# Edge weights of a graph kernel: plain scatters with marked repeats in place of accumulating scatters

## The edit

Scatters no longer accumulate. Eight may be in flight in place of four. So that no address is written twice, VectorE finds repeats during attention: it compares each edge's key with those of the 64 edges before it in the sorted order, in four pieces of 403 columns, eight tiles for each piece (`find_repeats`, called once per chunk in the first 32 of 49 tiles). Edges that repeat an earlier one get an address outside of the matrix, and up to eight of them per partition and piece are noted. GpSimd's scatters wait for the marks of their piece (`marked`). Behind attention's scatters GpSimd gathers address and weight of the noted repeats (64 small gathers), and at the end of dense-out it adds them with 32 accumulating scatters, in pairs, each pair after the one before has landed. `SHARES` changes: no scatters in `n0`, `t0`, `q` nor behind `out`. During dense-in VectorE also tests that the edges are sorted and that no piece had more than eight repeats; the last general loop is entered fully if the test fails. In the count stage the addresses are stored in DRAM, and the last 64 edges of the partition before are loaded beside each row.

The diff, cut. Left out: tile and semaphore declarations, the test's evaluation (7 small VectorE operations in `judge`), and the replacement of `c.bad`, `c.columns_i` and `c.tiles_i` by the last layer's own ones.

```diff
+LANES = 8
+BACK = 64
+RANKS = 8
+SPARES = PIECES * RANKS
+MARK_TILES = 8
+PADS = P * ROW - EDGES
+AWAY, SPARE = 63 << 20, 62 << 20
...
-SHARES = {"build": 0, "n0": 16, "t0": 5, "q": 7, "attention": 706, "a0": 5, "v": 7, "o": 7, "b0": 5, "n1": 17, "h1": 11,
-          "in": 414, "a1": 5, "p1": 7, "p2": 7, "b1": 5, "n2": 17, "h2": 11, "out": 250, "a2": 5, "p3": 7, "bn1": 14, "p4": 7,
-          "bn2": 14, "b2": 5, "n3": 58}
+SHARES = {"attention": 720, "a0": 7, "v": 10, "o": 10, "b0": 7, "n1": 23, "h1": 16, "in": 540, "a1": 7, "p1": 10, "p2": 10,
+          "b1": 7, "n2": 23, "h2": 16, "out": 206}
...
-def scatter_weights(nc, c, pool, stage):
+def scatter_weights(nc, c, pool, stage, marked=None):
 
     names = list(SHARES)
+    if stage not in names:
+        return
     first = sum(SHARES[k] for k in names[:names.index(stage)])
     for n in range(first, first + SHARES[stage]):
-        j = n // PIECES + PER_PIECE * (n % PIECES)
-        if n >= PIECES:
-            pool.wait_ge(c.landed[n % PIECES], 16 * (n // PIECES))
-        nc.gpsimd.indirect_dma_start(c.dense_weights[:, :], bass.IndirectOffsetOnAxis(ap=c.place[:, j:j + 1], axis=0),
-                                     c.weight[:, j:j + 1], None, compute_op=ALU.add).then_inc(c.landed[n % PIECES], 16)
+        if marked is not None and n % PER_PIECE == 0:
+            pool.wait_ge(marked, n // PER_PIECE + 1)
+        if n >= LANES:
+            pool.wait_ge(c.landed[n % LANES], 16 * (n // LANES))
+        nc.gpsimd.indirect_dma_start(c.dense_weights[:, :], bass.IndirectOffsetOnAxis(ap=c.place[:, n:n + 1], axis=0),
+                                     c.weight[:, n:n + 1], None).then_inc(c.landed[n % LANES], 16)
+
+
+def gather_repeats(nc, c, pool, marked):
+
+    places, weights = c.place_table[:].rearrange("(n o) -> n o", o=1), c.edge_weight[:].rearrange("(n o) -> n o", o=1)
+    pool.wait_ge(marked, PIECES)
+    for k in range(PIECES * RANKS):
+        nc.gpsimd.indirect_dma_start(c.repeat_place[:, k:k + 1], None, places,
+                                     bass.IndirectOffsetOnAxis(ap=c.repeat_at[:, k:k + 1], axis=0)).then_inc(c.repeats_read, 16)
+        nc.gpsimd.indirect_dma_start(c.repeat_weight[:, k:k + 1], None, weights,
+                                     bass.IndirectOffsetOnAxis(ap=c.repeat_from[:, k:k + 1], axis=0)).then_inc(c.repeats_read, 16)
+
+
+def add_repeats(nc, c, pool):
+
+    for k in range(LANES):
+        pool.wait_ge(c.landed[k], 16 * len(range(k, ROW, LANES)))
+    pool.wait_ge(c.repeats_read, 32 * PIECES * RANKS)
+    n = 0
+    for r in range(RANKS):
+        for pair in ((0, 2), (1, 3)):
+            if n:
+                pool.wait_ge(c.repeats_added, 16 * n)
+            for k in pair:
+                at = k * RANKS + r
+                nc.gpsimd.indirect_dma_start(c.dense_weights[:, :], bass.IndirectOffsetOnAxis(ap=c.repeat_place[:, at:at + 1], axis=0),
+                                             c.repeat_weight[:, at:at + 1], None, compute_op=ALU.add).then_inc(c.repeats_added, 16)
+                n += 1
...
-            for k in range(PIECES):
-                eng.wait_ge(c.landed[k], 16 * PER_PIECE)
+            for k in range(LANES):
+                eng.wait_ge(c.landed[k], 16 * len(range(k, ROW, LANES)))
+            eng.wait_ge(c.repeats_added, 16 * PIECES * RANKS)
...
+                nc.gpsimd.memset(c.edges_back, -P * 8192).then_inc(back_cleared, 1)
+                nc.gpsimd.iota(spare_i, [[1, SPARES]], base=0, channel_multiplier=SPARES).then_inc(spares_numbered, 1)
                 for t in range(HI + 1):
                     if t >= ZEROS_AT_ONCE:
                         pool.wait_ge(c.zeroed[t % ZEROS_AT_ONCE], 16 * (t // ZEROS_AT_ONCE))
                     zero_weights(pool, c, t)
                 for k in range(ZEROS_AT_ONCE):
                     pool.wait_ge(c.zeroed[k], 16 * len(range(k, HI + 1, ZEROS_AT_ONCE)))
-                scatter_weights(nc, c, pool, "build")
...
+                sp.dma_start(c.place_table[0:P * ROW].rearrange("(p c) -> p c", c=ROW), c.place[:, :]).then_inc(back_loaded, 16)
+                sp.wait_ge(spares_made, 1)
+                sp.dma_start(c.place_table[P * ROW:].rearrange("(p c) -> p c", c=SPARES), spare_places).then_inc(back_loaded, 16)
+                sp.wait_ge(back_cleared, 1)
+                sp.dma_start(c.edges_back[1:P, :], c.packed[ROW - BACK:P * ROW - BACK].rearrange("(p c) -> p c", c=ROW)[:, 0:BACK]
+                             ).then_inc(back_loaded, 16)
...
+                dve.wait_ge(spares_numbered, 1)
+                nc.vector.tensor_scalar(c.spare_f[:, :], spare_i, float(P * ROW), None, ALU.add)
+                nc.vector.tensor_scalar(spare_places, spare_i, SPARE, None, ALU.bitwise_or).then_inc(spares_made, 1)
...
+                    if t == 4:
+                        pe.wait_ge(tested, 1)
+                        nc.tensor.matmul(c.psum[4][:, 0:2], c.ones[:, :], tests, start=True, stop=True).then_inc(tests_summed, 1)
...
+                def test_order(h):
+                    now = slice(BACK + h * half, BACK + (h + 1) * half)
+                    before = slice(BACK + h * half - 1, BACK + (h + 1) * half - 1)
+                    long_before = slice(h * half, (h + 1) * half)
+                    if h == 0:
+                        link(nc.vector.tensor_scalar(receivers, c.edges_wide, 13, None, ALU.arith_shift_right))
+                    nc.vector.tensor_tensor(far, receivers[:, now], receivers[:, long_before], ALU.is_gt)
+                    link(nc.vector.tensor_tensor(sorted_h, receivers[:, now], receivers[:, before], ALU.is_ge))
+                    link(nc.vector.tensor_tensor(far, far, sorted_h, ALU.mult))
+                    link(nc.vector.tensor_reduce(halves[:, h:h + 1], far, AX.X, ALU.add))
...
                 scatter_weights(nc, c, pool, "out")
+                add_repeats(nc, c, pool)
...
-                scatter_weights(nc, c, pool, "attention")
+                nc.gpsimd.iota(column_i, [[1, PER_PIECE]], base=1, channel_multiplier=0).then_inc(numbered, 1)
+                nc.gpsimd.iota(row_i, [[1, 1]], base=-1, channel_multiplier=ROW).then_inc(numbered, 1)
+                scatter_weights(nc, c, pool, "attention", marked)
+                gather_repeats(nc, c, pool, marked)
+                pool.wait_ge(c.repeats_read, 32 * PIECES * RANKS)
...
+                def find_repeats(t, k):
+                    piece, first = t // MARK_TILES, t % MARK_TILES * MARK_TILES
+                    base = piece * PER_PIECE
+                    place = c.place[:, base:base + PER_PIECE]
+                    if first == 0 and k == 0:
+                        link(nc.vector.tensor_scalar(key_i, c.edges_wide[:, base:base + BACK + PER_PIECE], 65535, None,
+                                                     ALU.bitwise_and))
+                        nc.vector.tensor_copy(key, key_i).then_inc(keyed, 1)
+                        dve.wait_ge(keyed, piece + 1)
+                    if 1 <= k <= MARK_TILES:
+                        back = first + k
+                        into = again if back <= 2 else same
+                        if back > 4:
+                            dve.wait_ge(joined, piece * (BACK - 2) + back - 4)
+                        nc.vector.tensor_tensor(into[back % 2], key[:, BACK - back:BACK - back + PER_PIECE],
+                                                key[:, BACK:BACK + PER_PIECE], ALU.is_equal).then_inc(compared, 1)
+                    if 2 <= k <= MARK_TILES + 1 and first + k - 1 > 2:
+                        back = first + k - 1
+                        dve.wait_ge(compared, piece * BACK + back)
+                        if back > 4:
+                            dve.wait_ge(joined, piece * (BACK - 2) + back - 4)
+                        nc.vector.tensor_tensor(again[back % 2], again[back % 2], same[back % 2], ALU.max).then_inc(joined, 1)
+                    if first + MARK_TILES == BACK and k == MARK_TILES + 2:
+                        dve.wait_ge(joined, (piece + 1) * (BACK - 2))
+                        link(nc.vector.tensor_tensor(again[0], again[0], again[1], ALU.max))
+                        nc.vector.tensor_scalar(away, again[0], float(AWAY), None, ALU.mult)
+                        link(nc.vector.tensor_scalar(keep, again[0], -1.0, None, ALU.add))
+                        link(nc.vector.tensor_tensor(place, place, keep, ALU.bitwise_and))
+                        link(nc.vector.tensor_tensor(place, place, away, ALU.bitwise_or))
+                        link(nc.vector.scalar_tensor_tensor(out=away, in0=column_h, scalar=row_f, in1=again[0],
+                                                            op0=ALU.add, op1=ALU.mult))
+                        if piece == PIECES - 1:
+                            link(nc.vector.scalar_tensor_tensor(out=again[0], in0=c.edges[:, base:base + PER_PIECE],
+                                                                scalar=float(FAR_NODE * 8192), in1=again[0],
```

(15 more changed lines are left out.)

79 lines of the change are left out of this document (67 added, 12 removed).

## The computation

```python
edge_index = jnp.stack([src, dst])
h = jnp.maximum(_layernorm(x), 0.0)
x = x + attention(h, Wq, Wk, Wv, Wo, edge_index)            # softmax over the edges of a receiver
h = jnp.maximum(_layernorm(x), 0.0)
x = x + gin_with_edge_features(h, edge_attr_128, src, dst)  # sum of h[src] + edge_attr by dst, then an MLP
h = jnp.maximum(_layernorm(x), 0.0)
x = x + gin_batchnorm(h, edge_index)                        # sum of h[dst] by src, MLP with batch norms
h = jnp.maximum(_layernorm(x), 0.0)
x = x + segment_sum(h[src] * edge_weight[:, None], dst)     # the layer that needs the weights
```

## The kernel as it stood

| | us |
|---|---|
| time before, median of 3 runs (4562.47 to 4565.82) | 4563.82 |
| the profiled execution | 4559.5 |
| its span, first to last instruction | 4557.7 |
| attention, dense-in, dense-out, weighted product (about) | 1361, 799, 487, 557 |
| busy in the span: TensorE, VectorE, ScalarE, GpSimd | 3696.9, 2266.2, 1142.6, 2614.3 |
| L403, 1612 scatters: busy on GpSimd | 2522.7 |

### Its profile

The page is one execution under the profiler, slowest core; times in us unless marked ns, Lnnn a source line. Parts: engine busy times, 40 slices in busy tenths (PEclk is TensorE's granted clock), DMA queues, the critical chain, the costliest instruction groups (busy, mean ns, idle before and its releaser), DMA issues. The chain is left out here.

```text
span 4557.7 us, 65781 instructions
## 1 busy us (share of the span) xinstructions
PE 3696.9 (81%) x25023; PEld 2829.7 (62%) x25023; DVE 2266.2 (50%) x6910; ACT 1142.6 (25%) x1394; POOL 2614.3 (57%) x1712
## 2 busy tenths in 40 slices
PE   4777762999999999995389999994588972099997
PEld 3555541777777777774268888882244531099997
DVE  7999993666666666663545555554111024000000
ACT  2555542554555455542300000002100002000000
POOL 2000006877888788774778878886788857600000
PEclk8999996999999999997689999997799986599998
DMA  7999967677667766774289999991799961477774
GB/s 275 407 407 402 400 277 171 123 133 126 116 117 132 128 118 117 130 127 110 29 235 250 252 249 250 249 231 3 122 169 165 168 101 1 89 310 301 290 297 158
DMA packets 1212082, 881.10 MB, mean 193 GB/s; under 512 B 870134, under 2 KB 1156569, under 8 KB 1186426
## 3 DMA queue, kind: packets, MB, share of 16 engines
q1 hardware_dynamic: 696098, 507.18, 39.8%
q0 software_dynamic: 259984, 163.39, 20.4%
q10 hardware_dynamic: 255688, 206.33, 14.7%
HBM read 445.68 MB, written 273.68 MB: 158 GB/s over the span
## 5 line engine op out<-in xcount | busy, mean ns | idle before, releaser
L403 POOL DMA_INDIRECT dense_weights<-edge_w,place x1612 | 2522.7, 1565 | 712.1 <-issue 437.1
L1201 DVE TENSOR_TENSOR arena<-ps,arena 128x512 f32<-128x512 f32 (+1 forms) x637 | 420.4, 660 | 474.4 <-PE ps L1110 471.7
L441 PE MATMUL ps<-arena 128*128 128x128 f32 x4802 | 537.9, 276 | 138.0 <-DMA arena<-dense_weights 138.0
L1100 PE MATMUL ps<-arena 128*128 128x512 f32 (+1 forms) x1274 | 615.3, 573 | 38.4 <-DVE maxima L1183 35.2
L1121 PE MATMUL ps<-arena 128*128 128x129 f32 x4802 | 632.7, 275 | 0.3 <-DVE arena L1201 0.3
L441 PEld LDWEIGHTS ps<-arena 128*128 128x128 f32 x4802 | 537.7, 192 | 138.2 <-DMA arena<-dense_weights 138.2
L1121 PEld LDWEIGHTS ps<-arena 128*128 128x128 f32 x4802 | 582.4, 191 | 1.6 <-issue 0.5
L679 PE MATMUL ps<-arena 128*128 128x294 f16 (+5 forms) x2744 | 441.6, 298 | 154.1 <-DVE arena L613 153.0
L887 PE MATMUL ps<-arena 128*128 128x384 bf16 x2401 | 429.3, 335 | 120.9 <-DMA arena<-edge_counts 95.0
L841 DVE TENSOR_SCALAR arena<-node_numbers,feature_keys 128x128 f32<-128x128 f32 x1764 | 395.1, 319 | 259.5 <-PE ps L815 247.5
L679 PEld LDWEIGHTS ps<-arena 128*128 128x128 f16 x2744 | 316.7, 144 | 278.9 <-issue 123.7
(11 more groups left out here) (245 smaller groups left out, 1814.1 us busy)
## 6 DMA issues: line engine op xcount, KB each, us to landing
dense_weights<-arena POOLq DMA_DIRECT2D x49, 3136.0 KB, 36.7
arena<-edge_counts SPq DMA_DIRECT2D x98, 1568.0 KB
arena<-in_edge_attr_dram ACTq DMA_DIRECT2D x196, 576.0 KB
arena<-dense_weights SPq DMA_DIRECT2D x25, 3136.0 KB
edge_counts<-arena SPq DMA_DIRECT2D x49, 1568.0 KB, 11.4
arena<-dense_weights ACTq DMA_DIRECT2D x24, 3136.0 KB
dense_weights<-edge_w,place POOLq DMA_INDIRECT x1612
h_table<-arena SPq DMA_DIRECT2D x16, 640.0 KB
```

Source lines behind the costliest of these rows:

```text
L403: nc.gpsimd.indirect_dma_start(c.dense_weights[:, :], bass.IndirectOffsetOnAxis(ap=c.place[:, j:j + 1], axis=0), c.weight[:, j:j + 1], Non ...
L441: last = nc.tensor.matmul(c.psum[t % 2][:, 0:D], ring[t % depth][:, h * P:(h + 1) * P], rows3[:, h, :], start=(h == 0), stop=(h == HI - 1))
L1100: nc.tensor.matmul(ps_score[n % 3][:, 0:m * P], queries[:, t * P:(t + 1) * P], c.ht[:, a * P:(a + m) * P], start=True, stop=True).then_inc ...
L1201: nc.vector.tensor_tensor(turned[n % 4][:, 0:m, :], ps_turn[n % 3][:, 0:m * P].rearrange("p (h d) -> p h d", d=P), c.count_tiles[t % 2][:, ...
```

## Expected

TensorE was taken to bound attention and dense-in, the DMA engines dense-out, and GpSimd's scatters the ends of short stages. Terms -106.8 + 1 + 17 - 3 - 4 = -95.8 us gave 4468 us on the median's scale, range 4445 to 4490.

## Measured

New time over old: 0.9783, so faster.

| | before | after |
|---|---|---|
| median us (lowest to highest) | 4564.20 (4562.47 to 4565.82) | 4464.29 (4461.95 to 4465.18) |
| ratio, 95% interval | | 0.9783 (0.9769 to 0.9798) |
| the profiled execution, its span | 4559.5, 4557.7 | 4464.4, 4462.6 |

What follows compares the result with a forecast made beforehand.

Steps and rivals of the forecast that it cites:

- The price of a scatter: All stages: a plain scatter costs 1.30 us with issue against 1.85 accumulating; bounds 1.25 and 1.93.
- Rival B: Distance between plain scatters doesn't fall enough: 4483 us at 1.40 us each, about 5230 at 1.93; chance 0.12.
- Part 1: Start and end stages, freed of scatters, shorten to the next engine's drain end: 106.8 us gained, bounds 100 to 112.
- Part 2: Short middle stages: larger shares of cheaper scatters cost about the same; counted as +1 us with two small count-stage instructions.
- Part 3: Attention: VectorE's marking of repeats fits its idle gaps except four tails, +17 us; the stage's head gains 3 us.
- the 28 plain tiles: Attention's marking tiles without a tail: compare and join, 0.82 us, fit VectorE's 0.90 us gap; nothing lost, upper bound 58 us.
- The head of the stage: First 32 us of attention: scatters wait for marks, leaving the full DMA engines less work; 3 us gained.
- The tails: Four attention tiles: linked operations ending each piece stall TensorE about 4.2 us each, 17 us, bounds 8 to 30.
- Part 4: Attention: GpSimd's scatters and gathers run from 1020 to 2039 us, ending with 79 us of cover, 20 lost to holding.
- Rival E: Attention: VectorE holds every scatter while marking, a whole compare added to each; 100 us later, 4568 us; chance 0.04.
- Part 5: Dense-in: 540 scatters for 414 take 702 of 799 us, covered; no cost, bounds 0 and 20 us.
- Part 6: Dense-out: DMA engines full, stage lasts as long as their work; 4 us gained, bounds -20 and +10; accumulating pairs covered.

Runs made afterwards that it cites:

- e2_before_plain: The kernel before with accumulation taken off its 1612 scatters, shares per stage as they were, repeated edges not summed: 4458.51 us, 0.9734 of before.
- e1_accumulate: The changed kernel with accumulation put back into its 1612 plain scatters, all else as it is: 5114.11 us in one run.
- e6_long_stages_only: The changed kernel with the 139 plain scatters of the short middle stages moved into attention, dense-in and dense-out: 4436.75 us, 0.969 of before.
- e3_no_compares: The changed kernel without the 256 comparisons and 248 joins in attention, tails kept on a constant mark: 4471.44 us, 0.9765 of before.
- e5_spread_tails: The changed kernel with each piece's tail instructions spread over chunks 1 to 12 of its eighth tile: 4441.26 us, 0.9697 of before.
- e9_out_few_matmuls: The changed kernel without three of seven matmuls per transposed tile in dense-out, first and last tile of a pass excepted: 4463.18 us in one run.

## Looking back

### Why the prediction was right, and where it wasn't

**The price of a scatter.** Taken as 1.00 + 0.30, measured 0.97 + 0.30. The step from one plain scatter and a stream of gathers held, and with it most of the result. Rival B didn't come; but the four-lane kernel shows that it was nearer than I saw. The eight lanes were in the diff and I gave them no term: without them the gain is 26 us by ratio and not 108. I also took it that the waits for landings of before, 127 us, would go as a matter of course.

**Part 1** forecast -106.8 and, without `q`, -105.4; measured -109.4: `n3` 79.1 (77.7 forecast), the batch norms 12.2 each as forecast, the rest 5.9 (3.5 forecast). Ahead of attention it was -5.1 where I had 1.4 for `q`. There `n0` and `t0` counted as nothing, but 1.7 us of it lie ahead of `n0`, and `e2_before_plain` gains 6.0 with its scatters in place.
`n3`'s barrier came 38.4 us after the one before it, as forecast ("near 40").

**Part 2**, the short middle stages, forecast about +1, measured -7.2 (-3.9 in the other trace of the changed kernel). The comparison of shares took 1.85 and 1.30 us for every scatter. In the two split stages they took longer, as in the earlier trace rows, before more than after. GpSimd's rows of `h1`, before and after:

```profile
L403 POOL DMA_INDIRECT dense_weights<-edge_w,place x11 | 20.9, 1900 | 8.4 <-PEq L733 5.3 <-issue 3.0
```

```profile
L412 POOL DMA_INDIRECT dense_weights<-edge_w,place x16 | 17.2, 1072 | 13.8 <-PEq L785 9.3 <-issue 4.6
```

That is 20.9 + 3.0 = 23.9 us against 17.2 + 4.6 = 21.8, where the forecast had 20.4 against 20.8; the two split stages gave 2.4 and 2.2 us. Two runs show that the short stages wait for their scatters: with accumulation they took 82 to 85 us more (`e1_accumulate`), and without any scatters (`e6_long_stages_only`) they lose another 34. What I missed was to ask why scatters should stay there at all, with 79 us of cover in attention (105 measured: GpSimd was through at 2035.2, SP at 2140.4).

**Part 3** failed in one term. Nothing for the 28 plain tiles: right (`e3_no_compares`). The head of the stage gave 3.3 us, as forecast; but `e2_before_plain`, whose plain scatters do run there, gains as much, so the missing scatters aren't needed for it. The tails failed: the step "about 4.2 us four times: 17 us" had the stall 1.0 us too short (5.2 measured) and left out what TensorE's clock does behind a stall, 3.3 us per tail. Together with the part that stays open a tail cost 8.8 us, and all four 35.3, which is outside of the bounds, 8 to 30. `e5_spread_tails` took 29 of it back.

**Part 4.** The first scatter started at 1014.5 (1020 forecast), the last gather near 2026 (2039), and held scatters cost 14 us (20 estimated). Rival E, a whole comparison added to each scatter, is refuted: of the 516 scatters up to the last mark, 66 were over 0.06 us longer, the others met a comparison late or not at all.

**Part 5** forecast nothing; measured -6.6. I read TensorE's busy share and called GpSimd covered, but did not read who reached the barrier last. It was GpSimd (queue, duration ns, start us, kernel before):

```profile
L776 POOLq DRAIN  x1: 10822/10822/10822, 3082.2 to 3082.2; - x1
...
L776 DVEq DRAIN  x1: 17/17/17, 3086.2 to 3086.2; - x1
```

3093.0 against 3086.2: 6.8 us that a cheaper scatter gives, and `e2_before_plain` gave 6.7 there.

**Part 6** failed in its rule. "The stage lasts as long as this work" took the DMA share of 1.00 for the bound. That share fell from 1.00 to 0.84 and the stage stayed (487.1, 488.5); `e2_before_plain` and `e9_out_few_matmuls` show that neither the scatters' packets nor, but for 6 to 8 us, TensorE's matmuls set its length. The pairs took 5.9 us each (3516.1 to 3608.3 and 1.85 behind it, for 16), against a bound of 9.3, and are covered.

### What to carry to other kernels

A long filler instruction on an engine that has to wait for nothing else should be asked for its options first: here one option, accumulation, was 0.58 us of 1.85 in 1612 instructions. When work is put into an engine's gaps, cut it so that each piece fits into one gap; a stall of a few microseconds costs TensorE the clock behind it too. And read the order in which engines reach a barrier in every stage, the long ones too: a busy share of 98% on one engine doesn't say that it ends last, and a DMA share of 1.00 doesn't say that the stage is bound by the DMA engines.

### What the runs showed of the hardware

An accumulating indirect DMA of 128 elements makes 144 packets of the software queue, a plain one 32 (8000 for the 250 of dense-out in `e2_before_plain`), though both move 128 elements of 4 bytes. The 250 of dense-out in the kernel before:

```profile
q0 software_dynamic: 36000, 0.14, 15.5%
```

Over the whole run that queue's share of the DMA engines' time fell from 20.4% to 10.5%, and with accumulation put back its packets rose from 86096 to 266640, which is 112 more for each of 1612 scatters.

With four plain scatters in flight, issued 1.27 us apart, GpSimd waited for a landing in 279 places of 1612, with eight in none. So some land more than four of these intervals after their issue, and a stream of plain ones needs more in flight than one of accumulating ones, 1.85 us apart. And a GpSimd stream whose period under hold equals VectorE's period can lock to it: 1.55 + 0.34 + 0.30 = 2.19 us, the chunk. In `e1_accumulate` 208 of the 329 scatters up to the last mark were over 0.06 us longer, in the changed kernel, with 1.27 us from one to the next, 66 of 516. With comparisons alone the same sum holds, but only 79 of 350 were; how the joins help to bring a scatter into place wasn't looked into.
